# Two graph layers: finish stages joined with what follows them, and GpSimd's products one slot at a time

**Profiler page.** One profiled execution on the slowest core, in us unless ns is written; L12 is line 12 of the kernel. 1 busy time (PEld: TensorE's weight loads), 2 busy tenths in 40 slices (PEclk: granted clock), 3 DMA queues, 4 the chain that ended last, 5 costly groups with the idle time before them and its releaser, 6 DMA issues. The chain is left out here.

```text
span 2685.2 us, 31616 instructions
## 1 busy us (share of the span) xinstructions
PE 1999.0 (74%) x7420; PEld 1406.8 (52%) x7420; DVE 1627.3 (61%) x3367; ACT 1053.8 (39%) x2689; POOL 1673.1 (62%) x1709
## 2 busy tenths in 40 slices
PE   1555556664799877799999999826699999999940
PEld 0343344443677763466666666613366666666620
DVE  9311111110566557488887877877578787787866
ACT  0133333332000024355555655524356565565620
POOL 3377777777100022788888888643688888888734
PEclk9787776677899988899999999968899999999975
DMA  3254353433798702544444444411444444444531
GB/s 91 65 123 120 120 119 120 117 121 90 225 266 263 213 16 96 128 113 114 113 114 113 114 113 111 77 49 52 123 111 114 114 113 110 115 113 113 95 98 48
DMA packets 208663, 311.71 MB, mean 116 GB/s; under 512 B 33444, under 2 KB 167590, under 8 KB 208519
## 3 DMA queue, kind: packets, MB, share of 16 engines
q0 software_dynamic: 64512, 171.82, 23.9%
q1 hardware_dynamic: 143847, 138.05, 19.9%
q10 hardware_dynamic: 160, 0.20, 0.0%
HBM read 243.75 MB, written 72.66 MB: 118 GB/s over the span
## 5 line engine op out<-in xcount | busy, mean ns | idle before, releaser
L1035 POOL DMA_INDIRECT gath<-gather_table,SRCI x880 | 843.0, 958 | 259.4 <-issue 225.2
L600 POOL DMA_INDIRECT rows_by_src<-gath,node x440 | 430.5, 978 | 155.0 <-issue 128.4
L571 PE MATMUL p_expd<-X,OHT 128*128 x880 | 323.0, 533 | 230.8 <-DVE OHT L543 230.7
L1095 PE MATMUL p_sums<-gath,OH 128*128 128x272 f32 x1760 | 461.1, 406 | 27.1 <-DVE node L1166 18.2
L1054 PE MATMUL p_expd<-gath,ident 128*128 128x512 f32 x880 | 421.7, 602 | 34.3 <-DMA gath<-gather_table,SRCI 33.8
L1058 PE MATMUL p_expd<-node,OHT 128*128 x1760 | 418.3, 381 | 0.0
L1058 PEld LDWEIGHTS p_expd<-node,OHT 128*128 128x128 f32 x1760 | 336.7, 191 | 141.9 <-issue 107.1
L571 PEld LDWEIGHTS p_expd<-X,OHT 128*128 128x128 f32 x880 | 224.5, 267 | 327.4 <-issue 285.8
L1095 PEld LDWEIGHTS p_sums<-gath,OH 128*128 128x128 f32 x1760 | 328.8, 195 | 100.6 <-issue 32.0
L1112 DVE SCALAR_TENSOR_TENSOR work<-p_expd,VEC 128x512 f32<-128x512 f32 x440 | 282.9, 684 | 120.7 <-PE p_expd L1058 110.4
L584 ACT ACTIVATE gath<-p_expd,node 128x256 f32<-128x256 f32 x440 | 172.7, 476 | 390.2 <-DVE gath L546 341.4
(11 more groups left out here) (242 smaller groups left out, 2046.7 us busy)
## 6 DMA issues: line engine op xcount, KB each, us to landing
gath<-rows_by_src SPq DMA_DIRECT2D x122, 514.0 KB, 4.5
LBC<-local_rows SPq DMA_DIRECT2D x330, 128.0 KB, 3.2
gath<-gather_table,SRCI POOLq DMA_INDIRECT x880, 3.0
rows_by_src<-gath,node POOLq DMA_INDIRECT x440, 3.3
gather_table<-gath SPq DMA_DIRECT2D x50, 132.0 KB, 1.8
node<-gather_table SPq DMA_DIRECT2D x10, 640.0 KB, 9.2
x<-X SPq DMA_DIRECT2D x5, 640.0 KB, 4.0
gath<-x SPq DMA_DIRECT2D x1, 3200.0 KB, 17.0
```

The costliest lines, as they stand in the source:

```text
L571: ins = pe.matmul(expd[q % 2][:, g // 2, (g % 2) * D:(g % 2 + 1) * D], OHT[:, q % 2, g * P:(g + 1) * P], Xv[:, bass.ds(tiles[g // 2], 1), ...
L600: pool.indirect_dma_start(sup_d[:, :], bass.IndirectOffsetOnAxis(POSI[:, i:i + 1], 0), U[:, q % 4, g, :], None, bounds_check=EP - 1, oob_i ...
L1035: pool.indirect_dma_start(ROWS[:, i % (RING * G), 0:XW], None, tab_d[:, :], bass.IndirectOffsetOnAxis(SRCI[:, i:i + 1], 0)).then_inc(gathe ...
L1095: ins = pe.matmul(sums[g // 2][:, 0:RW], OH[:, a % 2, g, :], slots(a, g, g + 1)[:, 0, :], start=(g % 2 == 0), stop=(g % 2 == 1))
```

**Timings so far.**

| what | us |
| --- | --- |
| time, median of 3 runs | 2687.62 (2686.94 to 2687.99) |
| the profiled execution's own time | 2686.97 |
| its span | 2685.2 |
| busy: PE, DVE, ACT, POOL | 1999.0, 1627.3, 1053.8, 1673.1 |
| stretch 1190 to 1790: PE, DVE, ACT, POOL busy | 534.30, 477.46, 335.15, 454.21 |
| POOL L1035, 880 transfers: busy, idle before them | 843.0, 259.4 (issue 225.2) |
| idle of POOL before a transfer: behind a product, behind a transfer | 0.16, 0.30 |
| one tile of the linear stage on DVE: STT L939, reduction L937 | 0.41, 0.40 |
| POOL: product by share L1325, residual L1328, each of a fifth | 3.35, 3.13 |
| ACT: gelu of a fifth, table load | 1.27, 1.28 |
| granted PE clock, 1190 to 1790 and 2550 to 2640 | 0.98, 0.66 |

**Task.**

```python
x = _layernorm(x + _L0_gnn_ref(x, src, dst, edge_weight, W, b))        # weighted segment sum, matmul, relu
def _gatv2_layer(x, src, dst, Wl, Wr, att, b):                         # n = 3125, D = 256, H = 8, C = 32
    xl = (x @ Wl).reshape(n, H, C); xr = (x @ Wr).reshape(n, H, C)
    e = jax.nn.leaky_relu(xl[src] + xr[dst], 0.2)                      # 50000 edges, and one loop per node
    score = jnp.einsum('ehc,hc->eh', e, att)
    ex = jnp.exp(score - segment_max(score, dst)[dst])
    alpha = ex / jnp.maximum(segment_sum(ex, dst)[dst], 1e-16)
    return segment_sum(alpha[:, :, None] * xl[src], dst).reshape(n, H * C) + b
h = x
for Wl, Wr, att, b in ((Wl0, Wr0, att0, b0), (Wl1, Wr1, att1, b1)):
    h = h + jax.nn.gelu(_gatv2_layer(h, src, dst, Wl, Wr, att, b), approximate=False)
return _layernorm(x + h)
```

**Modification.** The sums of the last groups go two to a step, the last (shorter) chunk is closed as soon as its scores are there, and the two halves of a sum are signalled one by one. GpSimd weighs its two slots in two products, with two transfers behind each. The rows of the table (XL), the bias and layer 1's weights are loaded during the edge stage; WA holds Wl times the scaled attention vector, so that TensorE makes each node's linear score. The finish of layer 0 and the linear stage of layer 1 become one stage, and so do the finish of layer 1 and the closing normalization, in five pieces of uneven size. Shares and bias that VectorE multiplies and adds lie in PSUM. In the last stage TensorE adds the three terms in PSUM, VectorE takes the moments from there, and ScalarE scales from there.

```diff
-for layer, (Wl, Wr, att, bias) in enumerate(gat):
+Wl, Wr, att = gat[0][0:3]
@@ edges of a layer @@
-STEPS = NG + LAG + WG + 1
+def sums_at(t):
+    late = NG - LAG
+    if t < NG:
+        return range(t - LAG, t - LAG + 1) if t >= LAG else range(0)
+    return range(min(NG, late + 2 * (t - NG)), min(NG, late + 2 * (t - NG) + 2))
+STEPS = NG + LAG // 2 + 1
-def chunk_at(t, lag):
-    u = (t - lag) // WG
-    return u if (t - lag) % WG == 0 and 0 <= u < NW else None
+def chunk_at(t, past):
+    for u in range(NW):
+        if WG * u + groups(u) - 1 + past == t:
+            return u
+    return None
@@ edges, SyncE, behind the last LBC load @@
+sp.wait_ge(expanded, NG)
+sp.dma_start(XL, tab_d[0:NP, 0:D].rearrange("(t p) d -> p t d", p=P)).then_inc(rows_back, 16)
+sp.wait_ge(next_in, 64 if layer < len(gat) - 1 else 16)
+sp.wait_ge(rows_back, 16)
@@ edges, GpSimd @@
-for q in range(NG + RING - 2):
-    a = q - RING + 2
-    if a >= 0:
-        pool.wait_ge(exps, 2 * (a // WG) + 2)
-        weigh(pool, a, 0, 2, slots(a, 0, 2)[:, :, D:XW]).then_inc(by_pool, 1)
-    if q < NG:
-        gather(q)
+def gather(q, g0, g1):
+    if q >= RING and g0 == 0:
+        pool.wait_ge(summed, 2 * (q - RING + 1))
+    pool.nop(nofuse=True)
+    for g in range(g0, g1):
+        i = G * q + g
+        pool.indirect_dma_start(ROWS[:, i % (RING * G), 0:XW], None, tab_d[:, :],
+                                bass.IndirectOffsetOnAxis(SRCI[:, i:i + 1], 0)).then_inc(gathered[q % RING], 16)
+for q in range(NG + RING - 2):
+    a = q - RING + 2
+    for half in range(2):
+        if a >= 0:
+            if half == 0:
+                pool.wait_ge(exps, 2 * (a // WG) + 2)
+            weigh(pool, a, half, half + 1, slots(a, half, half + 1)[:, :, D:XW]).then_inc(by_pool, 1)
+        if q < NG:
+            gather(q, 2 * half, 2 * half + 2)
@@ edges, TensorE, step t @@
+for a in sums_at(t):
+    pe.wait_ge(hots, a + 1)
+    pe.wait_ge(exps, 2 * (a // WG) + 2)
+    pe.wait_ge(by_pool, 2 * a + 2)
+    pe.wait_ge(by_dve, a + 1)
+    for k in range(2):
+        if a:
+            pe.wait_ge(added, 2 * a - 1 + k)
+        for g in (2 * k, 2 * k + 1):
+            ins = pe.matmul(sums[k][:, 0:RW], OH[:, a % 2, g, :], slots(a, g, g + 1)[:, 0, :], start=(g % 2 == 0), stop=(g % 2 == 1))
+        ins.then_inc(summed, 1)
@@ edges, VectorE, called at step NG + 1 of layer 0 @@
+def next_weights():
+    WT = OHT[:, 0, :].rearrange("p (k d) -> p k d", k=2)
+    dve.wait_ge(next_in, 64)
+    dve.wait_ge(hot_t, NG)
+    dve.wait_ge(expanded, NG)
+    dve.tensor_scalar(VEC[:, 2, :], VEC[:, 1, :], 1.0 - SLOPE, None, ALU.mult)
+    link(dve.tensor_scalar(VEC[:, 1, :], VEC[:, 1, :], SLOPE, None, ALU.mult))
+    link(dve.tensor_tensor(WT, WB[:, :].rearrange("p (k n) -> p k n", k=2)[:, :, 0:D],
+                           VEC[:, 1, :].unsqueeze(1).broadcast_to([P, 2, D]), ALU.mult))
+    dve.tensor_reduce(WA, WT.rearrange("p k (h c) -> p k h c", c=C), AX, ALU.add)
@@ finish of either layer @@
+kept = ps("kept", [P, 512])
+KEEP = kept[:, 0:NT * H].rearrange("p (t h) -> p t h", h=H)
+consts = ps("consts", [P, 512])
+BIAS, SLANT = consts[:, 0:D], consts[:, D:2 * D]
+top_ready, exps_ready, chain, shares_ready, own_ready, gelu_in, gelu_ready = (
+    sem("top_ready"), sem("exps_ready"), sem("chain"), sem("shares_ready"), sem("own_ready"), sem("gelu_in"), sem("gelu_ready"))
+BORDER = (0, 2, 6, 12, 18, 25) if layer < len(gat) - 1 else (0, 4, 10, 14, 20, 25)
...
+def shares(dve, link):
...
+    dve.tensor_tensor(SHARE, SW, DN, ALU.mult).then_inc(shares_ready, 1)
+    link(dve.tensor_tensor(KEEP, EDGE, DN, ALU.mult))
+def kept_part(dve, link, k):
+    A = ACC[:, span(k), 0:D]
+    link(dve.tensor_tensor(split(A), split(A), by_head(KEEP[:, span(k)]), ALU.mult))
+def merge(dve, link, k):
+    Y = XL[:, span(k)]
+    dve.wait_ge(own_ready, k + 1)
+    link(dve.tensor_tensor(Y, Y, ACC[:, span(k), 0:D], ALU.add))
+    dve.tensor_tensor(Y, Y, BIAS.unsqueeze(1).broadcast_to([P, size(k), D]), ALU.add).then_inc(gelu_in, 1)
+def own_parts(pool):
+    pool.wait_ge(shares_ready, 1)
+    for k in range(PIECES):
+        Y = XL[:, span(k)]
+        pool.tensor_tensor(split(Y), split(Y), by_head(SHARE[:, span(k)]), ALU.mult).then_inc(own_ready, 1)
@@ finish of layer 0 @@
+@block.gpsimd
+def _(pool):
+    own_parts(pool)
+    for t in range(NT):
+        pool.wait_ge(rows_copied, t + 1)
+        if t >= DEEP:
+            pool.wait_ge(self_ready, t - DEEP + 1)
+        pool.tensor_tensor(ZR[:, t % DEEP, :, 0:C], heads(LR[:, t % DEEP, 0, 0:D]), heads(LR[:, t % DEEP, 1, 0:D]),
+                           ALU.add).then_inc(z_ready, 1)
+        pool.tensor_copy(TARGET[:, t, :], LR[:, t % DEEP, 1, 0:D]).then_inc(target_copied, 1)
+        if t + 1 in BORDER:
+            k = BORDER.index(t + 1) - 1
+            pool.wait_ge(gelu_in, k + 1)
+            pool.memset(ACC[:, span(k)], 0.0)
+@block.scalar
+def _(act):
+    exponents(act)
+    def evacuate(t):
+        act.wait_ge(transposed, t + 1)
+        if t >= 2:
+            act.wait_ge(product, t - 1)
+        act.activation(XT[:, t % 2, 0:D], psum_t[t % 2][:, 0:D], ACT.Copy).then_inc(evacuated, 1)
+    gelu(act, 0)
+    evacuate(0)
+    for t in range(NT):
+        if t + 1 < NT:
+            evacuate(t + 1)
+        act.wait_ge(product, t + 1)
+        if t >= DEEP:
+            act.wait_ge(rows_stored[t % DEEP], 16 * (t // DEEP))
+            act.wait_ge(target_copied, t - DEEP + 1)
+            act.wait_ge(z_ready, t - DEEP + 1)
+        act.activation(LR[:, t % DEEP, :, 0:D], psum_o[t % 2][:, :].rearrange("p (k d) -> p k d", k=2), ACT.Copy).then_inc(rows_copied, 1)
+        if t >= DEEP:
+            act.wait_ge(self_ready, t - DEEP + 1)
+        act.activation(ZR[:, t % DEEP, :, C], psum_l[t % 2][:, 0:H], ACT.Copy)
+        act.activation(LR[:, t % DEEP, 0, D:XW], psum_l[t % 2][:, 0:H], ACT.Copy).then_inc(lin_copied, 1)
+        if t in GELUS:
+            gelu(act, 1 + GELUS.index(t))
...
+    transpose(0)
+    for t in range(NT):
+        if t + 1 < NT:
+            transpose(t + 1)
+        pe.wait_ge(evacuated, t + 1)
+        if t >= 2:
+            pe.wait_ge(lin_copied, t - 1)
+        for k in range(2):
+            pe.matmul(psum_o[t % 2][:, :], XT[:, t % 2, k * P:(k + 1) * P], WB[:, 2 * k * D:2 * (k + 1) * D],
+                      start=(k == 0), stop=(k == 1))
+        for k in range(2):
+            ins = pe.matmul(psum_l[t % 2][:, 0:H], XT[:, t % 2, k * P:(k + 1) * P], WA[:, k, :],
+                            start=(k == 0), stop=(k == 1))
+        ins.then_inc(product, 1)
+@block.vector
+def _(dve):
+    link = Chain(dve, chain)
+    def residual(k):
+        dve.wait_ge(gelu_ready, k + 1)
+        dve.tensor_tensor(Xv[:, span(k)], Xv[:, span(k)], XL[:, span(k)], ALU.add).then_inc(x_ready, 1)
+    def own(t):
+        dve.wait_ge(weighted, t + 1)
+        dve.wait_ge(lin_copied, t + 1)
+        dve.tensor_reduce(OWN[:, t, :], ZR[:, t % DEEP], AX, ALU.add).then_inc(self_ready, 1)
+    def tile(t):
+        Zt = ZR[:, t % DEEP, :, 0:C]
+        dve.wait_ge(z_ready, t + 1)
+        dve.scalar_tensor_tensor(Zt, Zt, 0.0, heads(SLANT), ALU.max, ALU.mult).then_inc(weighted, 1)
+        if t:
+            own(t - 1)
+    dve.tensor_copy(SLANT, VEC[:, 2, :])
+    shares(dve, link)
+    kept_part(dve, link, 0)
+    merge(dve, link, 0)
+    kept_part(dve, link, 1)
+    residual(0)
+    merge(dve, link, 1)
+    kept_part(dve, link, 2)
+    residual(1)
+    merge(dve, link, 2)
+    for k in range(PIECES):
+        half = (BORDER[k] + BORDER[k + 1]) // 2
+        for t in range(BORDER[k], half):
+            tile(t)
+        if 3 <= k + 2 < PIECES:
+            kept_part(dve, link, k + 2)
+            merge(dve, link, k + 2)
+        for t in range(half, BORDER[k + 1]):
+            tile(t)
+        if k + 2 < PIECES:
+            residual(k + 2)
+    own(NT - 1)
@@ finish of layer 1 @@
+sums_x = [ps(f"x{k}", [P, 512]) for k in range(6)]
...
+    def root(k):
+        act.wait_ge(moments, k + 1)
+        act.activation(RSTD[:, span(k), 0], MOM[:, span(k), 1], ACT.Sqrt).then_inc(rooted, 1)
+    def scale(k):
+        act.wait_ge(turned_over, k + 1)
+        for t in range(BORDER[k], BORDER[k + 1]):
+            act.activation(Xv[:, t, :], joint(t), ACT.Identity, bias=MOM[:, t, 1:2], scale=RSTD[:, t, 1:2]).then_inc(normed, 1)
+    exponents(act)
+    gelu(act, 0)
+    gelu(act, 1)
+    gelu(act, 2)
+    root(0)
+    root(1)
+    scale(0)
+    gelu(act, 3)
+    scale(1)
+    gelu(act, 4)
+    for k in (2, 3, 4):
+        root(k)
+        scale(k)
+@block.tensor
+def _(pe):
+    for t in range(NT):
+        if t in BORDER:
+            k = BORDER.index(t)
+            pe.wait_ge(x1_in[k], 16)
+        if t >= DEEP and t % 2 == 0:
+            pe.wait_ge(normed, t - DEEP + 2)
+        pe.matmul(joint(t), ident[:, :], Xv[:, t, :], start=True, stop=False)
+        pe.matmul(joint(t), ident[:, :], X1[:, t, :], start=False, stop=False)
```

(142 more changed lines are left out.)

306 lines of the change are left out of this document (189 added, 117 removed).

**After the run.** Change in run time: -1.4%.

The kernel took 2650.53 us (median of 4 runs, 2649.05 to 2653.77) against 2687.8 us for the kernel before beside it: 0.9858 of the time, 95% interval 0.9839 to 0.9876. It is faster by 37 us, where 84 us were forecast. The profiled execution took 2653.77 us, its span is 2652.0 us.

A forecast was written before the change was run, and what follows sets the result against it. The prediction had GpSimd set the pace of the gathers and VectorE bound the joined finish and linear stage. Gains of 2 (gathers), 28 (tails), 34 and 20 us (joined stages) made 84 us: 2604 us, between 2580 and 2630 us.

The forecast's parts named there:

- The joined finish stages: Stages behind both layers' last sums: 115.7 us to become about 82, 34 less; 90.5 us about 70, 20 less.
- the tails: From last score to last sum, 34.5 us in layer 0 to become about 20 us: 14 us less per layer, 28 in all.
- the first of them: Layer 0's last sum to layer 1's first transfer: VectorE bounds the joined stage, about 82 us, 34 less.
- sharing with GpSimd: In the joined finish and linear stage: some 15 us added to VectorE's work for sharing with GpSimd.
- GpSimd's halved products: In the gathers: half products of about 0.56 us, the middle one filling a 0.30 us gap; 2 us gained.
- The strongest way to the other side: In the gathers: half products take 0.85 us, 200 groups lose some 116 us, about 2722 us; slower by over 0.2%: chance 0.03.

**Why the prediction was wrong.**

**The main cause of the gain was forecast, nearly to its size.** The joined finish stages, with the loads that they need made earlier, are the whole of it. Alone, with the edge loops of before, they take the kernel to 2635.87 us, 0.9803 of the time before and 14.7 us less than the full change (2650.53 us). The stretch from layer 0's last sum to layer 1's first transfer fell from 115.7 to 86.4 us (82 forecast), that from layer 1's last sum to the end from 90.5 to 67.1 us (70 forecast). That is 52.7 us, where 54 were forecast. What failed lies beside it: of the 84 us forecast 28 were to come from the tails and 2 from the gathers, and in the profiled runs the tails (from the end of a gather to the last sum) gave 10.1 us, the gathers took 21.2 us more, and 8.4 us were lost ahead of layer 0's first transfer: 33.2 us of gain together, as the two spans differ.

**The engine named in the first of them was the wrong one.** The forecast had VectorE set the pace of the joined finish and linear stage. It does so at first (TensorE waits 14.2 and 3.2 us until VectorE has its first two residuals), but once the first pieces are through, TensorE does: in the 49 us from 1826 to 1875 it is busy 47.37 us and VectorE 30.70 us. (A line of a window: its length; busy time and count of PE, PEld, DVE, ACT and POOL; granted clock; DMA share and GB/s.)

```profile
1826.00:1875.00 49.00, 47.37 (x203) 27.85 (x201) 30.70 (x52) 23.49 (x84) 30.68 (x47) 1.00 0.17 57
```

Without the two small products that make the linear scores (layer 1 then works on other scores) a tile took 1.94 us in place of 2.34 us, and the stretch 77.0 in place of 86.4 us. So the number came out near in part by luck, by two errors against each other: the pace of TensorE was left out, and VectorE paid less for sharing with GpSimd than assumed: its passes and residuals in this stretch sum to 35.5 us, 5.5 us over the 30 us that the forecast had for them alone, where 15 us were counted. The timeline after the change shows how, while five GpSimd products follow each other from 1799.28 on, 13.48 us together:

```profile
1799.28 13.48 POOL L1405 TENSOR_TENSOR node<-node,work 128x512 f32<-128x512 f32 x5 [16.54 <-DVE work L1388]
...
1799.52 0.69 DVE L1393 TENSOR_TENSOR node<-node,p_kept 128x512 f32<-128x512 f32 x1
1800.49 2.31 DVE L1398 TENSOR_TENSOR node<-node 128x512 f32<-128x512 f32 x1 [0.28 <-POOL node L1405]
1802.84 0.69 DVE L1399 TENSOR_TENSOR node<-node,p_consts 128x512 f32<-128x512 f32 x1
```

The operations with one operand in PSUM (p_kept, p_consts) take 0.69 us beside GpSimd; the one of the same size with both in SBUF (L1398) takes 2.31 us. Before, the first of these passes took 3.51 us beside GpSimd and 1.48 us without it. The Trainium skill (GPSIMD Engine Reference, section 1, Specifications) says that GpSimd shares its SBUF interfaces with VectorE and that VectorE's instructions with two SBUF inputs contend; the trace agrees, 0.69 against 2.31 us.

**The first term that failed: GpSimd's halved products.** The forecast took 0.56 us for half of a 1.06 us product and called the split nearly even. It takes 0.63 us. By the two sizes (627 and 1059 ns for 256 and 512 elements) a product has 195 ns that do not halve, 1.69 ns an element. So a group has 0.20 us more of products and gets back some 0.1 us of gaps, because a product between two transfers stands where 0.30 us of issue stood. GpSimd sets the pace of the gather: its group went from 5.98 to 6.08 us, and the gathers from 648 and 650 to 659 and 660 us. With whole products put back and all else as changed the kernel took 2635.57 us: the split costs 15 us, where 2 us of gain were counted. The other 6 us or so of the gathers go with the new loops (652 us with whole products). The Trainium skill (GPSIMD Engine Reference, section 3.1, Elementwise — side-by-side cycle accounting) says that a GpSimd instruction passes two software dispatch hops, and gives no time for them; that these are the 195 ns no run here shows.

**The second term that failed: the tails.** From the last score to the last sum the forecast put about 20 us in each layer, for two sums a step and a chunk that closes early; it was 31.5 and 29.4 us, against 34.5 and 37.1 before, 11 us of gain in place of 28. Two sums a step do not shorten the sums. In layer 0 seven of them fill 21.1 of the last 27.8 us on TensorE, and the granted clock, 1.00 (2.4 GHz) until the last expansion, is 0.59 and 0.52 in two windows (1763 to 1770 and 1780 to 1786; mostly 1.2 GHz) after TensorE has begun to stand still between the transposes that close the last chunks (3.38 us busy from 1757 to 1763): a sum takes 3.97 us at 1763.96, and 2.07 us at full clock. At 2.07 us each the seven would take 14.5 us (an estimate). They take 21.1 us in layer 0 and 18.1 us in layer 1, so slow sums make some 7 and 4 us of the two stretches, and in 10.4 and 11.3 us of them no sum runs: the forecast of 20 us left little room for either. The order of the chain is the smaller part: with the last chunk's transposes ahead of the sums the carry came 5.8 us earlier, the end 3.3 and 2.3 us, and the kernel took 2651.25 us, no less than without, while its gathers took 3.1 and 1.9 us more. What full clock would have given was not tried, and so the clock's share is an estimate and not shown. Over the whole run the tails do not show: with whole products the new loops and the old ones take the same time, 2635.57 and 2635.87 us, since the gathers grow by 4 to 5 us a layer.

**What the forecast did not see: the split is worse without its company.** In the kernel before, the split alone cost 74 us (2761.84 us), the gathers growing from 648 and 650 to 684 us. GpSimd then has 42.0 us more of products and waits 33.6 us more for exponentials; the chunks that these belong to hang on TensorE, which was nearly full before (372 of 400 us busy, 28 us waiting at the carries). TensorE's new order within a step takes back 11 us only (2750.99 us; 15 us by the kernels before measured beside the two). The rest belongs to the other parts of the new loops; the sums signalled by halves are the likely one, by a wait of TensorE for VectorE's additions that is 27.1 us in 400 us without them and 3.6 us with them, but this was not shown by a run.

**The strongest way to the other side** (a half product that keeps most of the cost of a whole one, 0.85 us, and the kernel at 2722 us) did not come: at 0.63 us it keeps 0.07 us more than forecast. But it named the term that failed.

**Left open.** The stretch ahead of layer 0's first transfer is 8.4 us longer in the profiled run, and 3.4 to 5.5 us longer in the four other kernels with the joined stages; of the change only the load of the bias lies there, which it takes out. This loss is in the 37 us and in no term of the forecast. What makes the gathers some 6 us longer in all with the new loops and whole products is open too.

**What to carry to other kernels.**

Splitting an instruction on the engine that sets the pace costs its fixed part once more: take it from two sizes of the same operation in the trace before halving anything, and weigh it against the gap that the extra instruction fills. A serial stretch that is reordered cannot get shorter than the work of the engine that holds most of it, at the clock which that engine gets there (here seven sums, 21.1 of 27.8 us); sum that engine's instructions first, then count the waits. And a change of several parts is worth running part by part: here one part gave all of the gain, and the rest cost 15 us.

**What the runs showed that was not expected.**

The 440 indirect transfers of an earlier, untouched stage took 978 ns each in the kernel before and 994 ns in the changed one:

```profile
L600 POOL DMA_INDIRECT rows_by_src<-gath,node x440 | 430.5, 978 | 155.0 <-issue 128.4 <-ACT gath L584 26.4 <-DMA rows_by_src<-gath,node 0.3
```

```profile
L600 POOL DMA_INDIRECT rows_by_src<-gath,node x440 | 437.1, 994 | 156.1 <-issue 130.6 <-ACT gath L584 25.2 <-DMA rows_by_src<-gath,node 0.3
```

The first fence is the group of the kernel before, the second that of the changed one. In one profile of each kernel, all five with the joined stages have 991 to 994 ns, and the three without them 978 to 980 ns, so some 6 us of these transfers' time seem to go with the joined program and not with chance; what carries over stays open.
